# Turning the row maxima of two heads with one f32r product a query tile

### What is the reference?

```python
q = _rope((hn @ Wq + bq).reshape(mh))
k = _rope((hn @ Wk + bk).reshape(mh))
attn = jnp.einsum('bihd,bjhd->bhij', q, k) * scale
attn = jnp.where(mask, attn, -jnp.inf)
attn = jax.nn.softmax(attn, axis=-1)
out = jnp.einsum('bhij,bjhd->bihd', attn, v).reshape(b, s, N_HEADS * D_K)
```

### What does the change do?

`mc` becomes f32r, so VectorE writes the maxima in the form of f32r. For each block it is now a strip of 132 columns: the maxima of query tile t stand in column t (first head) and column 64 + t (second head). The 128 columns from t on are the weights of one f32r product with an f32r copy of the identity, which puts the first head's maxima into row 0 and the second's into row 64 of the result. Before, each head had an f32 product whose weights were its column of maxima repeated 64 times, so that all 64 rows held them. The weights of the shift's product were 1/64 everywhere; now they are 1 in row 0 and row 64 and 0 elsewhere.

```diff
+        id_r = sb("id_r", [P, P], F32R)
-        ones_r = sb("ones_r", [P, P], F32R)
+        pick_r = sb("pick_r", [P, P], F32R)
-        mc = sb("mc", [P, BLOCKS, TG, 2], F32)
+        mc = sb("mc", [P, BLOCKS, P + TG], F32R)
+            nc.scalar.activation(id_r[:, :], id_f[:, :], ACT.Copy).then_inc(id_rounded, 1)
-            nc.vector.memset(ones_r[:, :].bitcast(F32), 1.0 / DK).then_inc(out_stored, 16)
-            nc.vector.memset(mc[:, :, :, :], 0.0).then_inc(normed, 1)
+            nc.vector.memset(pick_r[:, :].bitcast(F32), 0.0).then_inc(out_stored, 15)
+            dve.wait_ge(out_stored, 15)
+            for a in range(2):
+                last = nc.vector.memset(pick_r[DK * a:DK * a + 1, :].bitcast(F32), 1.0)
+            last.then_inc(out_stored, 1)
+            nc.vector.memset(mc[:, :, :].bitcast(F32), 0.0).then_inc(normed, 1)
+            def row_maxima(t):
+                return mc[:, t // TG, 0:P].rearrange("p (a i) -> p a i", a=2)[:, :, t % TG]
+
-                dst = mc[:, t // TG, t % TG, :] if parts == 1 else mpart[:, t % 2, :, c]
+                dst = row_maxima(t) if parts == 1 else mpart[:, t % 2, :, c]
-                    nc.vector.tensor_reduce(mc[:, t // TG, t % TG, :], mpart[:, t % 2, :, 0:parts],
+                    nc.vector.tensor_reduce(row_maxima(t), mpart[:, t % 2, :, 0:parts],
                                             AX.X, ALU.min).then_inc(m_rows, 1)
-                    last = nc.tensor.matmul(dst[a], ones_r[rows, :], aux[rows, q0:NB], start=False, stop=not diag)
+                    last = nc.tensor.matmul(dst[a], pick_r[rows, :], aux[rows, q0:NB], start=False, stop=not diag)
                 for t in range(TG):
-                    for a, rows in enumerate(halves):
-                        last = nc.tensor.matmul(x_ps[rows, t * P:(t + 1) * P], mc[:, blk, t, a:a + 1].broadcast_to([P, DK]),
-                                                id_f[:, :], start=True, stop=True, skip_group_check=True)
+                    last = nc.tensor.matmul(x_ps[:, t * P:(t + 1) * P], mc[:, blk, t:t + P],
+                                            id_r[:, :], start=True, stop=True, skip_group_check=True)
                 last.then_inc(m_turned, 1)
+            pe.wait_ge(id_rounded, 1)
             turn_maxima(0, 0)
```

More of the change, by code:

```diff
@@ L265, in postln_block_kernel @@
         m_rows = sem("m_rows")
+        id_rounded = sem("id_rounded")
         m_turned = sem("m_turned")
```

### What does the profiler show before the change?

The page is one execution under the profiler, slowest core; times in us unless marked ns, Lnnn a source line. Parts: engine busy times, 40 slices in busy tenths (PEclk is TensorE's granted clock), DMA queues, the critical chain, the costliest instruction groups (busy, mean ns, idle before and its releaser), DMA issues.

```text
span 2188.7 us, 38909 instructions
## 1 busy us (share of the span) xinstructions
PE 2073.8 (95%) x15488; PEld 1311.4 (60%) x15488; DVE 1549.2 (71%) x2181; ACT 915.9 (42%) x1262; POOL 1401.2 (64%) x1206
## 2 busy tenths in 40 slices
PE   6889999999999999999999999999999989999997
PEld 5555555555555555555555555555555545788986
DVE  7577767676778776767767777767777765666654
ACT  4434343444343434434344444443444344534442
POOL 3368777777787876677878787878787878100000
PEclk9899999999999999999999999999999999999999
DMA  6411212121212122122121212121112131222200
GB/s 207 132 44 46 57 42 61 38 65 35 61 32 63 33 74 69 46 67 68 44 59 44 59 44 59 44 59 34 49 35 55 34 131 44 76 93 75 98 10 29
DMA packets 116154, 132.25 MB, mean 60 GB/s; under 512 B 15248, under 2 KB 71184, under 8 KB 115728
## 3 DMA queue, kind: packets, MB, share of 16 engines
q1 hardware_dynamic: 115984, 129.92, 20.1%
HBM read 56.47 MB, written 39.85 MB: 44 GB/s over the span
## 4 chain that ended last, share of the span: by engine, by line
PE 68%; DVE 20%; DMA 3%; issue 3%; SPq 3%; ACT 2%; POOL 1%; ACTq 0%; DVEq 0%
PE o_ps L1261 15%; DVE mpart L875 8%; PE m_ps L1200 8%; PE s_ps L1221 5%; PE s_ps L1225 4%; PE s_ps L1227 4%; PE s_ps L1223 4%; PE x_ps L1155 3%; DMA rot<-qr 3%; SPq L387 3%; DVE qc L902 3%; PE x_ps L1243 3%; PE x_ps L1268 2%; PE x_ps L1157 2%; PE x_ps L1156 2%
## 5 line engine op out<-in xcount | busy, mean ns | idle before, releaser
L561 POOL TENSOR_TENSOR acc<-acc,pt 128x512 f32<-128x512 f32 (+3 forms) x1024 | 1199.1, 1204 | 209.5 <-ACT pt L615 209.1
L875 DVE TENSOR_REDUCE mpart<-m_ps 128x2 f32<-128x1024 f32 (+2 forms) x576 | 625.0, 1085 | 309.6 <-PE m_ps L1200 227.4
L615 ACT ACTIVATE pt<-s_ps 128x1024 f32<-128x1024 f32 (+3 forms) x640 | 544.3, 896 | 701.4 <-PE s_ps L1227 334.3
L1261 PE MATMUL o_ps<-pt,v 128*64 128x512 f32 (+3 forms) x2560 | 538.1, 541 | 0.0
L1200 PE MATMUL m_ps<-qk 64*128 64x512 f32 (+3 forms) x1280 | 288.1, 446 | 62.6 <-DVE mpart L875 52.9
L1200 PEld LDWEIGHTS m_ps<-qk 64*128 64x128 f32 x1280 | 120.7, 185 | 367.9 <-DVE mpart L875 211.4
L1261 PEld LDWEIGHTS o_ps<-pt,v 128*64 128x64 f32 x2560 | 159.7, 137 | 222.6 <-issue 202.6
L556 POOL TENSOR_TENSOR acc<-pt 128x512 f32<-128x512 f32 (+1 forms) x128 | 166.8, 1325 | 160.5 <-ACT pt L615 160.5
L1221 PE MATMUL s_ps<-qk 64*128 64x512 f32 (+3 forms) x1280 | 253.4, 392 | 0.0
L1225 PE MATMUL s_ps<-qk 64*128 64x512 f32 (+3 forms) x1280 | 234.7, 362 | 0.0
L1227 PE MATMUL s_ps<-aux,ones_r 64*128 64x512 f32 (+3 forms) x1280 | 234.7, 362 | 0.0
(11 more groups left out here) (168 smaller groups left out, 2883.1 us busy)
## 6 DMA issues: line engine op xcount, KB each, us to landing
rot<-qr SPq DMA_DIRECT2D x512, 64.0 KB, 2.0
attn<-o_sum SPq DMA_DIRECT2D x64, 256.0 KB, 2.3
o_raw<-attn SPq DMA_DIRECT2D x8, 2048.0 KB, 9.0
v<-v_far SPq DMA_DIRECT2D x16, 768.0 KB, 5.3
v_far<-v_part SPq DMA_DIRECT2D x48, 256.0 KB, 2.0
w_raw<-in_wqkv SPq DMA_DIRECT2D x34, 128.0 KB, 4.8
v_far<-v SPq DMA_DIRECT2D x16, 256.0 KB, 2.6
v<-v_far SPq DMA_DIRECT2D x16, 256.0 KB, 4.5
```

Of the source, the lines that this page charges most:

```text
L561: nc.gpsimd.tensor_tensor(sums, sums, probs, ALU.add).then_inc(summed, 1)
L615: nc.scalar.activation(pt[:, u % SLOTS, :, q0:NB], s_ps[:, two:two + 2, q0:NB], ACT.Exp, scale=SCALE)\
L875: nc.vector.tensor_reduce(dst, m_ps[:, :, 0:w], AX.X, ALU.max, negate=True).then_inc(maxed, 1)
L1261: last = nc.tensor.matmul(o_ps[rows, q0:NB], v[par][:, j, rows], pt[:, u % SLOTS, a, q0:NB], start=(j == 0), stop=(j == n - 1), skip_group ...
```

### What were the times without the change?

| | before |
|---|---|
| median of 3 runs | 2189.78 us (2185.9 to 2190.99) |
| profiled execution, its own time | 2190.48 us |
| span of the profiled execution | 2188.7 us |
| TensorE (PE) busy | 2073.8 us, 95% of the span |
| VectorE (DVE) busy | 1549.2 us, 71% |
| GpSimd (POOL) busy | 1401.2 us, 64% |
| ScalarE (ACT) busy | 915.9 us, 42% |
| mean granted TensorE clock | 0.986 |

### What happened to the run time?

Run time stayed within half a per cent, down by 0.38%.

| | before | after |
|---|---|---|
| median | 2189.76 us (20 runs) | 2180.69 us (20 runs) |
| range | 2185.9 to 2194.25 | 2177.57 to 2187.85 |
| span of the profiled execution | 2188.7 us | 2176.4 us |
| PE busy | 2073.8 us | 2065.5 us |
| mean granted TensorE clock, profiled execution | 0.986 | 0.983 |

The ratio after to before is 0.9962, 95% interval 0.9954 to 0.997: faster by 0.38%, 8 us between the means and 9 between the medians, where 22 were forecast. The profiled pair lies 12.3 us apart. The 20 of after have 0.9818 (2181.6 us in the mean), none above 0.984.

A forecast was written before the change was run, and what follows sets the result against it. The prediction took TensorE to set the pace: a turn saves 1.02 - 0.45 - 0.16 = 0.41 us, 26 us over 64 turns, about 22 after a fifth lost to waits, giving 2168 us, range 2153 to 2182.

The forecast's parts named there:

- the 26 of the forecast: Over 64 turns, a saving of about 0.41 us each (1.02 - 0.45 - 0.16), before the loss to waits.
- TensorE's time is mostly on the path that sets the end: From 1190 to 1870 us TensorE sets the pace, busy 657.5 of 680 us; the turns sit between its products.
- Four f32r products of 128 columns at 0.11 us each: The new turn: four full-array f32r products, estimated at 0.11 us each, 0.45 a turn, instead of 1.02 before.
- flow at 0.055: Short products of the new turn at the full rate, 0.055 us each, would save some 40 us.
- the way to end slower: New turn's products at a quarter rate, 0.21 us each, with exposed weight loads: about 2196 us; chance of slower 0.04.
- The step from f32r to f32: Cost of f32 products following f32r work, 0.16 us a turn; it moves behind the turn to the value products and stays.
- A fifth is lost to waits for the row maxima: TensorE already waits 40 us for VectorE's row maxima; arriving sooner it waits longer, leaving about 22 us of gain.
- The start is worth a microsecond at most: Larger memsets at the start, one identity copy and strided writes of the maxima cost a microsecond at most.

### Why was the prediction wrong?

The main cause of the measured outcome: the shorter turn took 0.28 us off TensorE's path, 64 times, 18 us and not the 26 of the forecast, because the merged product added 0.15 us behind the turn and kept what stood in front of it; and about 10 of these 18 us were not gained. That left the 8 us (0.9962, 0.9954 to 0.997). For the missing 10, the runs show one thing that goes with them: TensorE ran longer at its lower clock (mean granted clock 0.9818 instead of 0.9862), worth up to 7 us. They are missing in the first eight of the 16 passes. With the new turn in the last eight passes alone, the clock stayed at 0.9867, the 32 short turns gained 9.2 us for a worth of 9.0 (7.1 with the clock corrected), and the kernel was as fast as with all 64.

The sum of the means, in us: 64 turns, -18.0; the fixed parts of the change, about +1 (with the f32 turn put back alone and all else kept, 0.8 above before, corrected for the clock); the clock, 0.0044 at 1.6 us for each 0.001, +7; left over, about +2. Together -8, from 2189.3 to 2181.6. The clock's term rests on a fit within the runs of one kernel and is rather too large. With the new turn in the first pass alone the clock fell by 0.0026 and 3 us were lost (2.1 slower, with 1.1 of worth) where the fit says 4; with the old turn put back in the first pass alone the clock rose by 0.0030 and 2 us came back where the fit says 5. Each of these times is uncertain by 3 to 4 us. Of the 28 turns of passes 2 to 8, worth 7.8 us, 1.4 came, with 0.0019 less of clock, 3 us by the fit. What took the rest is open.

Point by point:

- *TensorE's time is mostly on the path that sets the end, since it is busy for 657.5 of 680 us.* Right for added work: with each turn's four products issued twice the kernel took 26 us more in the mean for 29 us of products. For removed work it was too generous: with half of each f32 turn left out, 28 us of TensorE's time, it gained only 16, or 22 with the clock corrected.
- *Four f32r products of 128 columns at 0.11 us each.* Right: single starts are 0.11 us apart. They do not flow at 0.055, and the way to end slower, the quarter rate at 0.21 us each, did not occur.
- *The step from f32r to f32, 0.16 us, moves from in front of the turn to behind it.* This term failed: there are two steps now. One in front stays (0.05 us before the second product, and the turn's first product still stands 0.17 us behind four small products that take 0.07 elsewhere), and one of 0.15 us came behind (0.09 before the value products, 0.05 within them, rounded). A turn saved 0.28 us, not 0.41, so 18 us and not 26. It was read as a step between types. The rows fit one between shapes better: in the kernel after, an f32r product of the full array (128x128 weights) that follows f32r products in half of the rows is charged 0.43 us on the chain of waits and the next of its kind 0.23, with no change of type. The turn before used halves of the columns, like the value products behind it, so no step was between them; the merged turn uses the full array. The Trainium skill, TensorEngine Tiling (Array Packing), section Key Properties, says that a change of tiling mode, other than a change of tile, drains the engine. The 0.20 us between the two rows just named agree. And a change of type alone cost nothing in the kernel before: f32 transposes in the full array follow full-array f32r products at 0.109 us each, and the f32r product behind them is charged 0.12 us like the next. A transpose is one instruction, a product of the old turn two, and no run separates type from shape at the turn itself.
- *A fifth is lost to waits for the row maxima.* More than half of the 18 us was lost, and the waits of the forecast are not what shows: in the profiled run they did not grow (40.2 us before, 39.5 after, from 190 to 1870 us). With the clock corrected about a fifth is missing where work was removed, 22 us gained of 28 with half of each turn left out and 7.1 of 9.0 with the last 32 turns alone, so for that part the size was near; the traces don't show its cause. The clock's part the prediction put at nothing, although the profile page showed the granted clock below one in the first slices. The arithmetic is also off by one: a fifth of 26 taken off leaves 21, not 22.
- *The start is worth a microsecond at most.* The memsets, the copy, the strided writes and the new weights together came to 2.1 us in the mean with the old turn put back (95% interval -0.5 to 4.7), 0.8 with the clock corrected, so the forecast is not contradicted. What was left out is what the short turn does to the clock there: with it in the first pass alone the mean clock was 0.9828, against 0.9854 with the old turn everywhere and all else the same.

What stays open: why the clock falls more often with the short turn in the first pass and in passes 2 to 8, and whether it is the shorter work or only the shifted times. With the four products of each new turn issued twice, which makes it longer than the old one, the mean clock of four runs was 0.9832, and they don't decide it. Each fall in the two traces, but for the last behind TensorE's last product, follows waits of TensorE of about a microsecond or more. One wait for VectorE of 2.11 us stands in the first pass both before and after, and the clock fell behind it only after the change (pairs of products then follow at 0.42 us instead of 0.23). The same holds for a wait of 1.83 and 1.85 us near 690 us. The length of the wait does not decide it, and no run took such a wait away.

### What carries over to other kernels?

Merging products of two half-array tiles into one of the full array buys fewer instructions and can add a step of shape where the neighbours work in halves: price the neighbours in the chain of waits, not the group alone, here 0.28 us instead of the 0.43 that the turn itself lost. Where TensorE shows granted clock below one behind short waits, a shorter piece of its work can be followed by more time at the lower clock: compare the mean clock over many runs of both kernels before explaining the time, and try the change by stages, against the kernel that differs in that stage alone. Here the new turn in the last eight passes alone brought all of the gain (2182.2 us in the mean, 2181.6 with all).

### What did the runs show of the hardware?

- Four turns shortened by 0.28 us each, all in the first pass, lowered the mean clock from 0.9854 (10 runs) to 0.9828 (11 runs), with all else the same; the time rose by 2.1 us in the mean (95% interval -0.6 to 4.7).
- The trace of after shows the clock at the lower level for 74.9 us in 17 stretches, that of before for 61.2 us in 13. A fall at 122 us of after stands behind waits of 1.3 and 1.0 us; a wait of 2.1 us at 134.7 us of before was followed by none.
- Within the runs of one kernel, 0.001 less of mean granted clock went with 1.6 us more (44 runs) and 1.7 us (20 runs), of some 2185.
- F32r products of 128 columns with 128x128 weights start 0.11 us apart, as those of 256 columns do (0.11 to 0.12); the columns alone do not set the pace at that size.
- From products in halves of the rows to a product in the full array, f32r on both sides, the chain charged 0.43 us instead of 0.23; f32 transposes between full-array f32r products added nothing (0.109 us each, and 0.12 for the product behind them).
